# Dot products of the edge attributes and the question vector: one product-and-sum instruction of DVE a row in place of a block product, sums on ACT and a sum on DVE

## The chip, the core and the metric

The kernel runs on one core of one Trainium2 chip. The metric is the device time of one execution in microseconds (us). The engines are PE (matrix products), DVE (VectorE), ACT (ScalarE), POOL (GpSimd) and SP (the queue that issues most of the DMAs).

## The reference

Four graph layers over 3,125 nodes and 53,125 edges with 128 features, each followed by a residual sum and a layer norm. The part that the change touches is the weight of each edge in the third layer:

```python
q = _l2norm(question_emb[0], axis=0)
edge_sim = _l2norm(edge_attr, axis=1) @ q      # 53125 x 128 attributes
for _ in range(NUM_LAYERS):                    # 2
    msgs = x[src] * edge_sim[:, None]
    x_new = jax.ops.segment_sum(msgs, dst, num_segments=num_nodes)
    x = ALPHA * x + (1.0 - ALPHA) * (x_new / deg)
```

So each edge needs the dot product of its attribute row with `q`, and the row's own norm.

## The kernel before

The program has two stages. The first, up to about 700 us, turns the edge list into dense tables in HBM: for each pair of node blocks the counts of edges and the sums of `edge_sim`. The second multiplies the node features by these tables, layer by layer, mostly on PE (L817).

The first stage is a software pipeline over 26 chunks of edges, `JS = [9] + [17] * 24 + [8]`: chunk n has `JS[n]` edges in each of 125 partitions, so `JS[n]` rows of 125x128 numbers. Every engine has its own loop over i from -4 to 27, with its work for the chunks i+4 to i-3 in a fixed order written out by hand; semaphores join the loops. For the dot products a chunk passes through these steps:

- SP loads the attributes of chunk i+4 into one of two buffers, `attr_buf[n % 2]` (L358). Ahead of it SP waits at L356 until `dots_done` says that chunk n-2, which had the same buffer, is through. Behind these loads stand, in program order on the same queue, the parts of the edge lists (`edges`, L341), at n = 3 the load of the node features `xa` (L362), and at n = 26 their second load `x0` (L370), which waits for the dot products of the last chunk. The stores of finished table blocks (L349, L352) are issued by SP too, at the head of each turn.
- ACT squares and sums the rows of chunk i+3 (`squares`, L493), rows 0 to 11 first and the other five behind the work on the slots.
- DVE multiplies the whole chunk i+2 by `q_n`, in place, with one instruction (L1103), and then sums its last third, rows `w * 2 // 3` to `w`, with one `tensor_reduce` (L1108).
- ACT sums the first two thirds of the products, one activation with an accumulator a row (L543): 6 rows in the first chunk, 11 in the full ones, 5 in the last. DVE and ACT each add one to `dots_done`.
- POOL multiplies the sums by the reciprocal norms and splits the result into three bf16 parts (L436 to L440); ACT copies these (L572), DVE spreads them (L1038, `rank_chunk`), PE routes them by matmul (L672), and two turns on DVE writes one-hot matrices (`hot_block`, L1061 to L1072) from which PE builds a block of the tables (L694 to L701). ACT moves each set of blocks to SBUF (`evict`, L506 and L508), where it waits until the slot's last store to HBM is out.

In turn i DVE does `rank_chunk(i)`, `one_hot_chunk(i + 1)` (L1047 to L1053), the reciprocal of chunk i+1 (L1098), the dot products of chunk i+2, and `hot_block(i - 2)`. In the turns 1 and 2 it also splits the node features (L1113, L1116, with ACT's casts L561 and L524 between), and in turn 2 it prepares the keys of chunks 4 to 25 (`edge_part(1)`).

Of the kernel before, what the change touches and what calls it, by code (L numbers as in the profile page):

```python
# [18 lines left out]
ALU = mybir.AluOpType  # L19
ACT = mybir.ActivationFunctionType  # L20
# [3 lines left out]
AXX = mybir.AxisListType.X  # L24

D = 128
N = 3125
E = 53125
B = 125
# [12 lines left out]
JS = [9] + [17] * 24 + [8]  # L42
NC = len(JS)
# [40 lines left out]
def program(nc, x, src, dst, attr, ty2, ty9, mem, wih0, bih0, bhh0, wt, wtb, linb,  # L84
            wd, bd, wc, bc, ws, bs, quest, wmsg, bmsg, embed, wih, whh, bih, bhh, out):
    with ExitStack() as ctx:
# [383 lines left out]
        def _(act):  # L470
# [39 lines left out]
            for i in range(FIRST, LAST):  # L510
                n = i + 1
                if 0 <= n < NC:
                    act.wait_ge(S["norm_in"], n + 1)
                    if n >= 2:
                        act.wait_ge(S["recip_done"], n - 1)
                    nc.scalar.activation(normr[:, n % 2, 0:JS[n]], norm2[:, n % 2, 0:JS[n]], ACT.Sqrt).then_inc(S["norm_out"], 1)
                if 0 <= i - 3 < NB:
                    evict(i - 3, range(5, SETS))
                n = i + 3
                if 0 <= n < NC:  # L520
                    squares(n, range(0, min(12, JS[n])))
                if i == 2:
                    act.wait_ge(S["xs_rest"], 1)
                    nc.scalar.copy(xs_a[:, 1, :, :], x_t).then_inc(S["xs_mid"], 1)  # L524
                b = i - 1
                if 0 <= b < NB:
                    act.wait_ge(S["routed"], i + 1)
                    if b >= 2:
                        act.wait_ge(S["hot_full"], 2 * (b - 1))
                        act.wait_ge(S["feat_done"], b - 1)  # L530
                    for h, batch in enumerate(batches(b)):
                        nc.scalar.copy(fields(b, h), slots[:, 0:6, b % 2, batch.start:batch.stop].unsqueeze(3).to_broadcast([128, 6, len(batch), 4]))
                    nc.scalar.copy(ftab[:, b % 2, :, 0], slots[:, CTL, b % 2, :])
                    nc.scalar.copy(ftab[:, b % 2, :, 3:12], slots[:, T9, b % 2, :].unsqueeze(2).to_broadcast([128, NS, 9])).then_inc(S["slots_read"], 1)
                    act.wait_ge(S["slots_read"], b + 1)
                    nc.scalar.copy(slots[:, :, b % 2, :], zrow[:, 0:7 * NS].rearrange("p (f s) -> p f s", s=NS)).then_inc(S["slots_out"], 1)
                m = i + 2
                if 0 <= m < NC:
                    act.wait_ge(S["prod_done"], m + 1)
                    if m >= 2:  # L540
                        act.wait_ge(S["sims_done"], m - 1)
                    for j in range(JS[m] * 2 // 3):
                        last = nc.scalar.activation(attr_buf[m % 2][:, j, :], attr_buf[m % 2][:, j, :], ACT.Identity, accum_out=dots[:, m % 2, j:j + 1])  # L543
                    last.then_inc(S["dots_done"], 1)
                if 0 <= n < NC and JS[n] > 12:
                    squares(n, range(12, JS[n]))
                if i == 0:
                    act.wait_ge(S["gi"], 1)
                    act.wait_ge(S["gru_ready0"], 1)
                    for k in range(2):  # L550
                        nc.scalar.activation(gru[:, k:k + 1], gi_ps[:, k:k + 1], ACT.Sigmoid, bias=gru[:, 6 + k:7 + k]).then_inc(S["gru_rz"], 1)
                    act.wait_ge(S["gru_t"], 1)
                    nc.scalar.activation(gru[:, 4:5], gru[:, 3:4], ACT.Tanh).then_inc(S["gru_n"], 1)
                k = i
                if 0 <= k < 16:
                    if k >= 1:
                        act.wait_ge(S["wt_used"], k)
                    act.dma_start(wtr, wt[:, k * 1024:(k + 1) * 1024]).then_inc(S["wt_in"], 16)
                if i == 0:
                    act.wait_ge(S["ld_x"], 16)  # L560
                    nc.scalar.copy(xs_a[:, 0, :, :], xa[0:B, :, :]).then_inc(S["xs_hi"], 1)  # L561
                n = i + 1
                if 0 <= n < NC:
                    w = JS[n]
                    if n in (0, 4):
                        act.wait_ge(S["fields_done"], 1 + n // 4)
                    if n >= 2:
                        act.wait_ge(S["rhs_ready"], n - 1)
                    nc.scalar.copy(fq[:, n % 2, ALL:, 0:w, :], f_bf[:, :, AT[n]:AT[n + 1]].unsqueeze(3).to_broadcast([B, 4, w, 4]))\
                        .then_inc(S["fq_done"], 1)  # L570
                    act.wait_ge(S["sims_done"], n + 1)
                    nc.scalar.copy(fq[:, n % 2, 0:ALL, 0:w, :], sim3[:, n % 2, :, 0:w].unsqueeze(3).to_broadcast([B, 3, w, 4]))\  # L572
                        .then_inc(S["fq_done"], 1)
                b = i - 3
                if 0 <= b < NB:
                    act.wait_ge(S["l0_done"], b + 1)
                    nc.scalar.copy(hT[:, b * B:(b + 1) * B], acc0).then_inc(S["h_out"], 1)
                if 0 <= i - 2 < NB:
                    evict(i - 2, range(0, 5))
# [344 lines left out]
        def _(dve):  # L924
            v = nc.vector
# [149 lines left out]
            for i in range(FIRST, LAST):  # L1075
                if i == FIRST:
                    dve.wait_ge(S["ld_q"], 16)
                    step(v.tensor_tensor(q_n[:, :], q_bc[:, :], q_bc[:, :], ALU.mult))
                    step(v.tensor_reduce(q_s[:, 2:3], q_n[:, :], AXX, ALU.add))
                    v.tensor_scalar(q_s[:, 0:1], q_s[:, 2:3], 1e-24, None, ALU.max).then_inc(S["q_ssq"], 1)  # L1080
                if i == -2:
                    edge_part(0)
                    dve.wait_ge(S["q_norm"], 1)
                    step(v.reciprocal(q_s[:, 3:4], q_s[:, 1:2]))
                    step(v.tensor_scalar(q_n[:, :], q_bc[:, :], q_s[:, 3:4], None, ALU.mult))
                if 0 <= i < NC:
                    rank_chunk(i)
                if i == NC:
                    dve.wait_ge(S["nov_ps"], 1)
                    v.tensor_copy(nov_i[:, :], nov_p).then_inc(S["nov_ready"], 1)  # L1090
                if 0 <= i + 1 < NC:
                    one_hot_chunk(i + 1)
                n = i + 1
                if 0 <= n < NC:
                    dve.wait_ge(S["norm_out"], n + 1)
                    if n >= 2:
                        dve.wait_ge(S["sims_done"], n - 1)
                    v.reciprocal(rnorm[:, n % 2, 0:JS[n]], normr[:, n % 2, 0:JS[n]]).then_inc(S["recip_done"], 1)  # L1098
                n = i + 2
                if 0 <= n < NC:  # L1100
                    w = JS[n]
                    dve.wait_ge(S["square_done"], n + 1)
                    v.tensor_tensor(attr_buf[n % 2][:, 0:w, :], attr_buf[n % 2][:, 0:w, :],  # L1103
                                    q_n[:, :].unsqueeze(1).to_broadcast([B, w, D]), ALU.mult).then_inc(S["prod_done"], 1)
                    dve.wait_ge(S["prod_done"], n + 1)
                    if n >= 2:
                        dve.wait_ge(S["sims_done"], n - 1)
                    v.tensor_reduce(dots[:, n % 2, w * 2 // 3:w], attr_buf[n % 2][:, w * 2 // 3:w, :], AXX, ALU.add).then_inc(S["dots_done"], 1)  # L1108
                if i == 0:
                    memory_gru()  # L1110
                if i == 1:
                    dve.wait_ge(S["xs_hi"], 1)
                    v.tensor_tensor(x_t, xa[0:B, :, :], xs_a[:, 0, :, :], ALU.subtract).then_inc(S["xs_rest"], 1)  # L1113
                if i == 2:
                    dve.wait_ge(S["xs_mid"], 1)
                    v.tensor_tensor(xs_a[:, 2, :, :], x_t, xs_a[:, 1, :, :], ALU.subtract).then_inc(S["x_split"], 1)  # L1116
                    edge_part(1)
                if i == NC - 1:
                    step(v.tensor_scalar(lost, kq[:, :, 0], 0.0, None, ALU.is_lt))
                    step(v.scalar_tensor_tensor(rank[:, :], rank[:, :], 128.0, lost, ALU.is_ge, ALU.max))  # L1120
                    v.tensor_reduce(nov[0:B, 0:1], rank[:, :], AXX, ALU.add).then_inc(S["nov_in"], 1)
                if 0 <= i - 2 < NB:
                    hot_block(i - 2)
# [212 lines left out]
```

## Time and profile before

| | us |
|---|---|
| median of 3 runs | 1400.52 (1399.73 to 1401.71) |
| the profiled execution, its own time | 1404.26 |
| its span in the profile | 1402.1 |
| busy over the span: PE, DVE, ACT, POOL | 1166.8, 787.8, 594.3, 158.7 |
| the chain that ended last | PE 50%, DVE 37%, ACT 5%, DMA 5% |

The profiled execution is the one whose rows are read below. Its own time is 3.7 us above the median and 2.2 us above its span. A busy share over the whole span is an average of the two stages; the rows by stage tell more.

### The profile page before, as it was taken

To read this page: it belongs to the slowest core of one execution; us is meant where nothing else is said; L and a number is where in the kernel's file an instruction comes from. 1 tells how busy PE (TensorE), PEld (TensorE's weight loads), DVE (VectorE), ACT (ScalarE), POOL (GpSimd) and SP (SyncE) were. 2 spreads that over 40 slices of the span, in tenths; PEclk is the share of its full clock that TensorE was granted. 3 is DMA by queue.
4 is the path that set the end of the run, shared out by engine and by line. 5 is a ranking of instruction groups with operands and counts; after the bars stand their busy time and mean duration, and the time that the engine had idled before them with its cause. 6 is when DMAs were issued, how large, how long until landed. Compare 5 with 4: busy or idle time off the path is not lost.

```text
span 1402.1 us, 24253 instructions
## 1 busy us (share of the span) xinstructions
PE 1166.8 (83%) x9944; PEld 871.3 (62%) x9944; DVE 787.8 (56%) x951; ACT 594.3 (42%) x2258; POOL 158.7 (11%) x163
## 2 busy tenths in 40 slices
PE   0145898888888777759689999999999999999993
PEld 0134676666666565647566777777777777766772
DVE  6589999999999999988364001121000043223333
ACT  4655788879788888746401100000000000022223
POOL 1121131322222222223000000000000000000000
PEclk9967899999999999989989999999999999999997
DMA  5542656666565545326625565558888888654430
GB/s 116 130 102 92 201 214 200 215 192 223 186 229 176 210 156 203 119 94 256 249 77 161 156 205 175 171 171 299 294 301 294 307 289 306 225 153 134 138 97 19
DMA packets 130968, 264.22 MB, mean 188 GB/s; under 512 B 18992, under 2 KB 77530, under 8 KB 127828
## 3 DMA queue, kind: packets, MB, share of 16 engines
q1 hardware_dynamic: 126494, 252.87, 53.4%
q10 hardware_dynamic: 4334, 9.39, 2.8%
q8 instruction: 100, 1.64, 0.5%
q14 instruction: 40, 0.33, 0.1%
HBM read 180.63 MB, written 81.60 MB: 187 GB/s over the span
## 4 chain that ended last, share of the span: by engine, by line
PE 50%; DVE 37%; ACT 5%; DMA 5%; issue 3%; SPq 1%; ACTq 0%; DVEq 0%
PE banks L817 40%; DVE arena L1072 8%; DVE arena L1070 8%; DVE arena L1038 5%; DVE arena L1103 3%; DVE arena L1034 2%; DMA arena<-in_edge_attr 2%; DMA xa<-in_x 2%; PE banks L831 2%; DVE arena L1027 1%; PE banks L714 1%; DVE r_t L1029 1%; DMA sim_sum<-arena 1%; ACT arena L506 1%; PE gx L672 1%
## 5 line engine op out<-in xcount | busy, mean ns | idle before, releaser
L817 PE MATMUL banks<-arena 125*128 125x375 bf16 (+3 forms) x2750 | 443.8, 321 | 9.0 <-DVE arena L1132 6.4
L817 PEld LDWEIGHTS banks<-arena 125*128 125x128 bf16 (+1 forms) x2750 | 311.5, 114 | 136.1 <-DVE arena L1132 5.5
L694 PE MATMUL banks<-arena 128*128 128x375 bf16 x650 | 217.1, 348 | 85.1 <-issue 28.7
L506 ACT CAST arena<-banks 128x750 bf16<-128x750 f32 (+1 forms) x225 | 167.6, 745 | 90.5 <-PE banks L697 77.0
L598 ACT COPY arena<-banks 128x375 f32<-128x375 f32 (+1 forms) x50 | 18.5, 423 | 357.4 <-PE banks L817 357.4
L672 PE MATMUL gx<-arena 125*128 125x364 bf16 x425 | 88.9, 373 | 78.4 <-DVE arena L1038 78.4
L697 PE MATMUL banks<-arena 128*128 128x125 bf16 x650 | 150.8, 232 | 0.0
L696 PE MATMUL banks<-arena 128*128 128x125 bf16 x650 | 150.8, 232 | 0.0
L1070 DVE TENSOR_TENSOR arena<-iota,countsT 128x4992 bf16<-128x4992 bf16 (+2 forms) x50 | 138.0, 2759 | 3.2 <-PE cnt L701 3.2
L1072 DVE TENSOR_TENSOR arena<-arena,countsT 128x4992 bf16<-128x4992 bf16 (+2 forms) x50 | 137.9, 2758 | 1.7
L493 ACT ACTIVATE countsT<-arena 125x128 bf16<-125x128 f32 x425 | 124.8, 307 | 19.6 <-DMA arena<-in_edge_attr 19.6
L694 PEld LDWEIGHTS banks<-arena 128*128 128x128 bf16 x650 | 68.3, 105 | 104.0 <-issue 49.9
L817 PE MATMUL banks<-arena,xa 125*128 125x375 f32 x500 | 132.7, 425 | 0.0
L1263 DVE TENSOR_TENSOR arena<-banks,halfdeg 125x512 f32<-125x512 f32 x10 | 6.9, 691 | 210.7 <-PE banks L849 210.7
L817 PEld LDWEIGHTS banks<-arena,xa 125*128 125x128 f32 x500 | 93.4, 188 | 37.6
L672 PEld LDWEIGHTS gx<-arena 125*128 125x128 bf16 x425 | 45.0, 111 | 114.8 <-DVE arena L1038 81.3
L701 PE MATMUL cnt<-countsT,arena 128*128 128x12 bf16 x650 | 115.3, 177 | 0.0
L714 PE MATMUL banks<-arena 125*128 125x125 bf16 x1875 | 108.6, 218 | 2.2 <-ACT arena L508 2.1
L714 PEld LDWEIGHTS banks<-arena 125*128 125x128 bf16 x1875 | 106.4, 97 | 5.7 <-ACT arena L508 2.8
L436 POOL TENSOR_TENSOR simv<-dots,rnorm 125x17 f32<-125x17 f32 (+2 forms) x26 | 55.7, 2143 | 465.0 <-DVE rnorm L1098 465.0
L508 ACT COPY arena<-banks 128x375 f32<-128x375 f32 (+1 forms) x225 | 103.7, 461 | 0.0
L697 PEld LDWEIGHTS banks<-arena 128*128 128x128 bf16 x650 | 68.3, 105 | 51.7 <-issue 16.9
(215 smaller groups left out, 1496.5 us busy)
## 6 DMA issues: line engine op xcount, KB each, us to landing
arena<-sim_sum SPq DMA_DIRECT2D x50, 1562.5 KB, 6.6
arena<-count_all SPq DMA_DIRECT2D x50, 781.2 KB, 4.4
sim_sum<-arena SPq DMA_DIRECT2D x50, 562.5 KB, 2.8
arena<-in_edge_attr SPq DMA_DIRECT2D x24, 952.0 KB
count_all<-arena SPq DMA_DIRECT2D x25, 781.2 KB, 4.3
count_ctrl<-arena SPq DMA_DIRECT2D x25, 781.2 KB, 6.1
arena<-count_ctrl SPq DMA_DIRECT2D x25, 781.2 KB, 4.4
sim_sum<-arena SPq DMA_DIRECT2D x25, 437.5 KB, 2.5
```

The lines of the kernel that those rows point to most:

```text
L493: last = nc.scalar.activation(junk[:, j, :], attr_buf[n % 2][:, j, :], ACT.Square, accum_out=ssq[:, n % 2, j:j + 1])
L506: nc.scalar.copy(st_c[b % 2][:, :, lo:hi, :], ps[:, 0:hi - lo, B:3 * B].rearrange("p c (m n) -> p m c n", n=B)).then_inc(S["set_out"], 1)
L508: nc.scalar.copy(st_s[u % SLOTS_S][:, first:first + hi - lo, :], ps[:, 0:hi - lo, 0:B]).then_inc(S["set_out"], 1)
L672: last = nc.tensor.matmul(gx[:, 0:7 * KEYS].rearrange("p (f k) -> p f k", k=KEYS), lanes[:, j, :], rhs[:, :, j, :], start=False, stop=Fals ...
L694: nc.tensor.matmul(to[:, 0:3 * B].rearrange("p (k n) -> p k n", n=B), hot[:, SRC, i, :], hot[:, HI:CTL + 1, i, 0:B], start=first, stop=Fal ...
L696: nc.tensor.matmul(to[:, 0:B], hot[:, SRC, i, :], hot[:, MID, i, 0:B], start=False, stop=False, skip_group_check=True)
L697: last = nc.tensor.matmul(to[:, 0:B], hot[:, SRC, i, :], hot[:, LO, i, 0:B], start=False, stop=end, skip_group_check=True)
L701: last = nc.tensor.matmul(cnt[:, b * F:(b + 1) * F], hot[:, ALL, i, :], featc[:, b % 2, t, :], start=False, stop=False, skip_group_check=True)
L714: nc.tensor.matmul(acc0, xs_a[:, p3, s, :], st_c[b % 2][0:B, COUNT, s, :], start=(s == 0 and p3 == 0), stop=False)
L817: last = nc.tensor.matmul(to[h][:, 0:HALF[h]].rearrange("p (b n) -> p b n", n=B), lhs, piece[:, lo:hi, r, :], start=(s == 0 and p3 == 0), ...
L1070: v.tensor_tensor(hot[:, ALL:SRC + 1], numbers, field[:, ALL:SRC + 1], ALU.is_equal).then_inc(S["hot_all"], 1)
L1072: last = v.tensor_tensor(hot[:, LO:HI + 1], hot[:, ALL].unsqueeze(1).to_broadcast([128, 3, nt, 32, 4]), field[:, LO:HI + 1], ALU.mult)
```

## The change

ACT's loop over the rows of products (L537 to L544) is gone. On DVE the block product and the partial sum are replaced by one `tensor_tensor_reduce` a row: it writes the products in place as before and leaves the sum in `dots`. The last one adds two to `dots_done`, so the counts that others wait for stay the same. The semaphore `prod_done` is no longer used. The wait for `sims_done` (that POOL has read the last `dots` of this half) now stands ahead of the first row.

```diff
@@ ACT, in the loop over i
-                m = i + 2
-                if 0 <= m < NC:
-                    act.wait_ge(S["prod_done"], m + 1)
-                    if m >= 2:
-                        act.wait_ge(S["sims_done"], m - 1)
-                    for j in range(JS[m] * 2 // 3):
-                        last = nc.scalar.activation(attr_buf[m % 2][:, j, :], attr_buf[m % 2][:, j, :], ACT.Identity, accum_out=dots[:, m % 2, j:j + 1])
-                    last.then_inc(S["dots_done"], 1)
@@ DVE, in the loop over i, n = i + 2
                     dve.wait_ge(S["square_done"], n + 1)
-                    v.tensor_tensor(attr_buf[n % 2][:, 0:w, :], attr_buf[n % 2][:, 0:w, :],
-                                    q_n[:, :].unsqueeze(1).to_broadcast([B, w, D]), ALU.mult).then_inc(S["prod_done"], 1)
-                    dve.wait_ge(S["prod_done"], n + 1)
                     if n >= 2:
                         dve.wait_ge(S["sims_done"], n - 1)
-                    v.tensor_reduce(dots[:, n % 2, w * 2 // 3:w], attr_buf[n % 2][:, w * 2 // 3:w, :], AXX, ALU.add).then_inc(S["dots_done"], 1)
+                    for j in range(w):
+                        last = v.tensor_tensor_reduce(attr_buf[n % 2][:, j, :], attr_buf[n % 2][:, j, :], q_n[:, :], 1.0, 0.0,
+                                                      ALU.mult, ALU.add, dots[:, n % 2, j:j + 1])
+                    last.then_inc(S["dots_done"], 2)
```

In the changed file every line behind the removed block has a number that is smaller by eight.

DVE, one turn in the middle of the first stage, before: the end of `one_hot_chunk`, the reciprocal, the two instructions of the dot products, and the start of `hot_block`.

```order
L1053 TENSOR_REDUCE r_t<-arena 125x17 [waits dve]
L1098 RECIPROCAL rnorm<-normr 125x17 [waits sims_done,norm_out,dve]
L1103 TENSOR_TENSOR arena<-arena,q_n 125x2176 [waits square_done]
L1108 TENSOR_REDUCE dots<-arena 125x6 [waits sims_done,prod_done]
L1061 TENSOR_TENSOR countsT<-ftab,fpat 128x312 [waits hot_used,slots_out]
L1070 TENSOR_TENSOR arena<-iota,countsT 128x5376 [waits hot_used]
L1072 TENSOR_TENSOR arena<-arena,countsT 128x5376 [waits hot_all]
```

The same place now, from the end of `one_hot_chunk` to the second row of the chunk.

```order
L1045 TENSOR_REDUCE r_t<-arena 125x17 [waits dve]
L1090 RECIPROCAL rnorm<-normr 125x17 [waits sims_done,norm_out,dve]
L1098 ISA arena,dots<-arena,q_n 125x128 [waits sims_done,square_done]
L1098 ISA dots 125x1
L1098 ISA arena,dots<-arena,q_n 125x128
L1098 ISA dots 125x1
```

Each row of the chunk has become two instructions, one on 125x128 and one that writes a single column and has no tensor as its input, without a wait between them; a full chunk has 17 such pairs, 34 instructions where two stood, and `hot_block` follows behind the last.

ACT, one turn in the middle of the first stage, before: the second half of `squares` stands behind the sums of L543.

```order
L532 CAST countsT<-gx 128x336 [waits feat_done,hot_full,routed]
L532 CAST countsT<-gx 128x288
L533 CAST ftab<-gx 128x26
L534 CAST ftab<-gx 128x26x9
L536 CAST gx<-zrow 128x7x26 [waits slots_read]
L543 ACTIVATE arena,dots<-arena 125x128 [waits sims_done,prod_done]
L543 ACTIVATE arena,dots<-arena 125x128 x10
L493 ACTIVATE countsT,ssq<-arena 125x128 x5
```

The same place now.

```order
L532 CAST countsT<-gx 128x336 [waits feat_done,hot_full,routed]
L532 CAST countsT<-gx 128x288
L533 CAST ftab<-gx 128x26
L534 CAST ftab<-gx 128x26x9
L536 CAST gx<-zrow 128x7x26 [waits slots_read]
L493 ACTIVATE countsT,ssq<-arena 125x128 x5
```

ACT lost 11 accumulating activations a full chunk, 275 in all, and the wait for the product ahead of them; nothing else moved on it.

## Rows read from the trace of the kernel before

**Rows 1.** Busy time by stretch: PE, PEld, DVE, ACT, POOL; granted clock, DMA share, GB/s

```profile
150.00:200.00 50.00, 44.74 (x528) 34.83 (x525) 49.21 (x43) 42.36 (x172) 12.23 (x12) 0.86 0.59 206
...
550.00:600.00 50.00, 39.16 (x495) 29.26 (x496) 49.02 (x46) 39.19 (x154) 11.84 (x12) 0.93 0.35 139
```

**Rows 2.** The chain that ended last, loop of the first stage: start, us, what

```profile
132.86 2.37 DVE arena L1103
...
156.54 2.37 DVE arena L1103
...
582.73 2.37 DVE arena L1103
```

**Rows 3.** DVE in order of time, dot products of one chunk: start, us, what

```profile
322.28 2.36 DVE L1103 TENSOR_TENSOR arena<-arena,q_n 125x2176 f32<-125x2176 f32 x1
324.68 0.95 DVE L1108 TENSOR_REDUCE dots<-arena 125x6 f32<-125x768 f32 x1
325.55 0.31 DVE L1061 TENSOR_TENSOR countsT<-ftab,fpat 128x312 bf16<-128x312 bf16 x1
```

**Rows 4.** The chain that ended last, within the first 113 us

```profile
33.02 3.22 ACT arena L543 x22
...
37.05 23.04 DMA xa<-in_x
...
73.87 3.33 ACT arena L543 x22
...
77.58 8.62 DMA arena<-in_edge_attr
...
89.84 2.76 ACT arena L524
```

**Rows 5.** DVE in order of time, start of the program: short instructions and waits

```profile
7.05 0.68 DVE L952 MEMSET arena<- 125x9 f32 x26
...
7.97 0.29 DVE L1078 TENSOR_TENSOR q_n<-q_bc 125x128 f32<-125x128 f32 x1
...
17.49 0.22 DVE L997 SCALAR_TENSOR_TENSOR f_bf<-arena 125x60 bf16<-125x60 f32 x1
17.62 0.18 DVE L998 TENSOR_SCALAR f_bf<-arena 125x60 bf16<-125x60 f32 x1
...
18.66 1.36 DVE L1103 TENSOR_TENSOR arena<-arena,q_n 125x1152 f32<-125x1152 f32 x1
...
24.62 0.22 DVE L1098 RECIPROCAL rnorm<-normr 125x9 f32<-125x9 f32 x1 [2.88 <-ACT normr L516]
...
92.62 3.49 DVE L1116 TENSOR_TENSOR arena<-arena 125x3200 bf16<-125x3200 f32 x1 [4.42 <-ACT arena L524]
```

**Rows 6.** SP's queue in order of time: DMA issues, start and us of issuing

```profile
23.78 8.23 SPq L341 DMA_DIRECT2D arena<-in_dst  x2
36.26 0.75 SPq L358 DMA_DIRECT2D arena<-in_edge_attr  x2
37.05 0.30 SPq L362 DMA_DIRECT2D xa<-in_x  x1
...
612.07 0.30 SPq L370 DMA_DIRECT2D arena<-in_x  x1
```

**Rows 7.** ACT in order of time, two rows of the sums in L543

```profile
301.28 0.30 ACT L543 ACTIVATE arena<-arena 125x128 f32<-125x128 f32 x1
301.49 0.19 ACT L543 ACTIVATION_READ_ACCUMULATOR arena<-arena 125x1 f32 x1
301.59 0.29 ACT L543 ACTIVATE arena<-arena 125x128 f32<-125x128 f32 x1
```

**Rows 8.** DVE in order of time, the dot products of the last chunk

```profile
606.41 1.16 DVE L1103 TENSOR_TENSOR arena<-arena,q_n 125x1024 f32<-125x1024 f32 x1
```

**Rows 9.** ACT in order of time, its longest wait for a store behind the loop

```profile
630.22 0.79 ACT L506 CAST arena<-banks 128x750 bf16<-128x750 f32 x1 [11.54 <-DMA sim_sum<-arena]
```

## The prediction

> **What bounds the kernel now.** I read the busy time by stretch first. Between 150 and 600 us DVE is busy for 49.0 to 49.2 us of every 50, PE for 39 to 45 and ACT for 39 to 42 [rows 1]. The reader is to see that only DVE has no gap there. The chain that ended last says the same: its pieces in the loop are DVE instructions, and L1103 comes back at a fixed distance, 20 times from 132.86 to 582.73 [rows 2]. That is (582.73 - 132.86) / 19 = 23.68 us a turn. So in the loop each microsecond that DVE gains or loses in a turn is gained or lost by the kernel, and ACT's time is free.
>
> It isn't so at both ends. In the first 113 us the chain runs through ACT's sums (L543) and the DMAs that SP can issue only behind them: at 33.02 the sums of chunk 1, then the attributes and the node features, at 73.87 the sums of chunk 3, then the attributes of chunk 5, ACT's squares and its cast L524, for which DVE waits 4.42 us at L1116 [rows 4, 5]. Behind the loop SP stands at L370, blocked by the dot products of the last chunk; at 612.07 it issues the load of `x0` and only then the stores, and ACT waits 11.54 us for one of these until 630.22 [rows 6, 9]. The change adds work to the engine that bounds the loop and takes it away from the path at the ends, so the two have to be summed.
>
> **What goes.** A full chunk takes DVE from the start of L1103 at 322.28 to the start of L1061 at 325.55 [rows 3]: 3.27 us, the overlap of neighbours already in it. On ACT two rows of the sums start 0.31 and in the further rows 0.29 us apart (301.28, 301.59) [rows 7], so ACT is relieved of some 11 x 0.29 = 3.2 us a chunk. In the loop this is worth nothing, since ACT isn't waited for by DVE there.
>
> **What comes: p, the time of one row on DVE.** Nothing in the trace is this instruction, so I build it up. It streams 128 columns of f32 from two SBUF tensors. The nearest row is L1078, a product of exactly this shape: 0.29 us [rows 5]. Neighbours without a wait overlap: L1108, on 768 columns, starts 0.87 us ahead of its follower L1061 (324.68, 325.55) [rows 3], and 768 columns at one a cycle of 0.96 GHz, the pace to which L1103's lengths point (2.36 us for 2176 and 1.36 for 1152 columns give 0.98 ns a column), are 0.80 us, so 0.07 us are fixed. L997, on 60 columns, starts 0.13 us ahead of L998 [rows 5]: 0.0625 and again 0.07. The main instruction should take 128 x 1.04 ns + 0.07 = 0.203 us.
>
> The second one of the pair reads the sum out. Bounds for it: MEMSETs of a few columns, which like it have no tensor as their input, take 0.68 / 26 = 0.026 us each back to back [rows 5], so at the least about 0.01; at the most it doesn't overlap at all and the pair costs 0.29 us of L1078 and another 0.15. In between lies what the same pair shows on ACT: the read starts 0.21 after its ACTIVATE and the next ACTIVATE 0.10 behind the read, which is when the first has ended [rows 7]. If DVE behaves alike, the pair takes as long as its main instruction, 0.29; if the read only pays the fixed 0.07, 0.203 + 0.07 = 0.27. I take p = 0.275, near the cheaper of the two, because 0.07 was seen twice on DVE itself. A full chunk then takes 17 x 0.275 = 4.68 us in place of 3.27, 1.41 more.
>
> The Trainium skill, "Vector Engine (DVE) Microarchitecture Reference", section "Measured stream behaviour on trn2", states about 75 ns per instruction after queue overlap, for multi-step programs too. By it the pair would cost 0.133 + 0.075 + 0.076 = 0.284 us and the sum below would end at +20; the trace's 0.07 agrees with it as far as ordinary instructions go.
>
> **The start.** The first chunk's dot products begin at 18.66 [rows 5] and end after 9p at 21.1. SP then issues attributes (0.75) and L341, which holds its queue for 8.23 us [rows 6], up to 30.1. The sums of chunk 1 no longer matter: without six rows of ACT's sums (6 x 0.29) the reciprocal that waits for ACT at 24.62 [rows 5] comes at 22.9, and chunk 1 is through at 23.0 + 4.7 = 27.7, ahead of 30.1. So the load of `xa` is issued at 30.1 + 0.75 + 0.04 = 30.9 instead of 37.05 [rows 6], 6.1 us sooner, and with it its landing after 23.04 us [rows 4] and the next turn of DVE. From there DVE is continuous up to chunk 4, and its 4.42 us of waiting at L1116 go: chunk 3 is through at its start plus 4.7 instead of when ACT's sums end, and from there the attributes, the squares and L524 all end before DVE arrives. Gain at the start: 6.1 + 4.4 = 10.5 us, which p changes by nine rows only.
>
> **The loop.** On DVE's path lie chunks 3 and 4 and the 20 of [rows 2], 22 in all: 22 x (4.68 - 3.27) = +30.9 us.
>
> **The end.** The last chunk's dot products start at 606.41 [rows 8] and now end after 8 x 0.275 = 2.2, at 608.6; SP was let go at 612.07 [rows 6] by ACT, which sums behind its work on the slots. The stores, and ACT's wait that ends at 630.22 [rows 9], come 3.5 us sooner against the loop.
>
> **Sum.** -10.5 + 30.9 - 3.5 = +16.9 us. In p: 9 + 22 x 17 + 8 = 391 rows hang on it, so the change is 391p - 90.6 us; a hundredth of a microsecond in p is 3.9 us, and it is nought at p = 0.232. The span of 1402.1 becomes 1419.0. The profiled execution took 1404.26, 3.7 above the median; from the median of 1400.5 the same difference gives 1417.4 us.
>
> The waits that move cost nothing by the rows: `sims_done` stands now ahead of the first row, but POOL's work of two chunks before is a turn old by then, and L1061 behind the rows waits for ACT's slots, which ACT finishes no later than before.
>
> **Rivals.**
>
> *Dearer row (slower than I say).* The read waits until the main instruction has drained and the next main one waits for the read: 0.29 + 0.15 = 0.44, giving +81 us (1482), the outer bound. For it: it is a special program with an accumulator that must be complete. Against: ACT's pair overlaps. A milder form is that two f32 sources and an accumulator stream at half pace: 0.203 + 0.133 + 0.07 = 0.406, +68 us (1469). L1078 and L1103 have two f32 sources and run at full pace, but have no accumulator. Chance of p above 0.31: 0.22, and 0.10 of it is the half pace.
>
> The same page of the Trainium skill, "Points that are easy to get wrong", says that the instruction shape with a scalar and two non-bf16 SBUF sources halves its throughput, for want of a port for the accumulator; that rule would make the half pace true here. No row of this kernel has that shape with its accumulator in use.
>
> *Faster.* The read slips in beside its neighbours as the MEMSETs do, for 0.01 us: p = 0.21, -8.5 us (1392). The place is the loop, where a chunk would cost 3.6 us, 0.3 more than before, or 6.6 us over 22 chunks, against 11.1 and 4.0 won at the ends. It decides from p below 0.225. For it: the instruction has no input to fetch, and the fetch seems to be what most of the fixed 0.07 is. Against: on ACT the same read isn't free, 0.10. Chance 0.20.
>
> *No change.* p between 0.225 and 0.239, the two halves cancel (1398 to 1403). Chance 0.08.
>
> *ACT's relief reaches the loop.* If PE waited for ACT's evictions and DVE for PE, the turn would shrink. DVE idles under 1 us in 50 [rows 1], so there is nothing for it to win; I give it no chance of its own.
>
> **The numbers.** The forecast, p from 0.24 to 0.31 and so 1404 to 1431, has a chance of 0.50. With the rivals the range that leaves out 2 in 10 goes from p = 0.21 to p = 0.37: 1392 to 1454. Faster by over 0.2% (2.8 us, about what a measurement of this kernel can tell from no change) 0.20, within it 0.08, slower 0.72.
>
> **What would show it.** DVE busy at 49 of 50 us still, in turns of 25.1 us; pairs of L1098 that start 0.275 us apart; no L543; the load of `xa` issued at about 31 us, no wait at L1116 and SP's L370 issued about 2.2 us behind the start of the last chunk's rows. The forecast is wrong if p is off by more than 0.03, if the load of `xa` doesn't start sooner (L341's 8.23 us might stretch), or if the stage behind the loop waits for something other than the stores, so that the 3.5 us are lost.

## The result, and the profile after

| | before | after |
|---|---|---|
| median, us | 1401.33 (9 runs, 1399.73 to 1402.19) | 1398.09 (9 runs, 1395.57 to 1398.87) |
| profiled execution, own time, us | 1404.26 | 1397.13 |
| its span, us | 1402.1 | 1395.3 |
| busy: DVE, ACT, POOL, us | 787.8, 594.3, 158.7 | 796.5, 515.1, 67.3 |

The ratio is 0.9977 with a 95% interval of 0.9966 to 0.9987: 3.2 us faster (1.8 to 4.8). In a later series on one chip it was 0.9978 (0.9968 to 0.9989). The forecast was 17 us slower, 1404 to 1431 us; the sign is wrong.

DVE in order of time, the dot products of one chunk in the loop (start, us, what); these rows answer to [rows 3]:

```profile
317.07 0.23 DVE L1098 CUSTOM_DVE_ANT_0 arena<-arena,q_n 125x128 f32<-125x128 f32 x1
317.23 0.08 DVE L1098 DVE_READ_ACCUMULATOR2_ANT dots<- 125x1 f32 x1
317.23 0.29 DVE L1098 CUSTOM_DVE_ANT_0 arena<-arena,q_n 125x128 f32<-125x128 f32 x1
317.44 0.08 DVE L1098 DVE_READ_ACCUMULATOR2_ANT dots<- 125x1 f32 x1
...
320.45 0.28 DVE L1098 CUSTOM_DVE_ANT_0 arena<-arena,q_n 125x128 f32<-125x128 f32 x1
320.66 0.08 DVE L1098 DVE_READ_ACCUMULATOR2_ANT dots<- 125x1 f32 x1
320.66 0.31 DVE L1053 TENSOR_TENSOR countsT<-ftab,fpat 128x312 bf16<-128x312 bf16 x1
```

The reader is to see two things. Each read of the accumulator begins at the very time at which the next main instruction begins: it takes no place of its own. And main instructions start 0.21 us apart; from 317.23 to 320.45 there are 15 steps, 0.215 each. The chunk takes 320.66 - 317.07 = 3.59 us where it took 3.27, not the 4.68 of the forecast.

The busy time by stretch (columns as in [rows 1]) says that DVE is still what bounds the loop, and that ACT has been relieved of a sixth of its work (42.36 to 35.41 us of 50, 39.19 to 32.45):

```profile
150.00:200.00 50.00, 44.05 (x536) 35.03 (x535) 49.28 (x125) 35.41 (x136) 5.52 (x17) 0.86 0.63 211
...
550.00:600.00 50.00, 37.81 (x491) 29.43 (x490) 49.18 (x109) 32.45 (x109) 4.09 (x12) 0.93 0.34 131
```

The chain that ended last, within the first 130 us; it answers to [rows 4]. ACT's sums are gone from it, the node features are asked for at 30.84 instead of 37.05, and DVE goes on at L1108 (L1116 before) without a wait, at 84.94 in order of time instead of 92.62:

```profile
30.84 25.41 DMA xa<-in_x
...
59.75 3.45 DVE arena L1030 x2
...
85.01 3.40 DVE arena L1108
```

SP's queue, the load of `x0` and the first store behind it, and ACT's wait for a store; they answer to the last rows of [rows 6] and to [rows 9]:

```profile
606.88 0.30 SPq L370 DMA_DIRECT2D arena<-in_x  x1
607.22 14.68 SPq L349 DMA_DIRECT2D sim_sum<-arena  x3
```

```profile
625.00 0.79 ACT L506 CAST arena<-banks 128x750 bf16<-128x750 f32 x1 [7.71 <-DMA sim_sum<-arena]
```

So the two profiled executions compare like this. DVE's second split of the node features (L1108, L1116 before) starts 7.7 us sooner. In the loop 1.3 us of that are left when chunk 23 is ranked (the chain has L1030 at 599.84, L1038 stood at 601.14), since 20 turns cost 0.31 to 0.32 us more each, 6.4. The load of `x0` is issued 5.2 us sooner, another 3.9, and the wait for the store ends 5.2 us sooner. Of the span's 6.8 us some 1.6 come behind that point and aren't explained by these terms; from the end of this wait to the end of the span fourteen profiles of this case took between 769.2 and 772.8 us, so 1.6 us are within what they differ by.

### The profile page after: what moved, and what is told of

Its sections match the earlier page's. It is cut to its first block, busy times and chain, and to the rows that moved or that the text cites. A ratio compares the mean times of both kernels' runs of the same rounds, so it can differ in the third digit from the quotient of the medians.

```text
span 1395.3 us, 24477 instructions
## 1 busy us (share of the span) xinstructions
PE 1169.0 (84%) x9944; PEld 875.2 (63%) x9944; DVE 796.5 (57%) x1749; ACT 515.1 (37%) x1708; POOL 67.3 (5%) x163
## 4 chain that ended last, share of the span: by engine, by line
PE 49%; DVE 41%; DMA 3%; ACT 3%; issue 2%; SPq 1%; ACTq 0%; DVEq 0%
PE banks L809 40%; DVE arena L1064 8%; DVE arena L1062 8%; DVE arena L1030 6%; DVE arena L1098 5%; DVE arena L1026 2%; DMA xa<-in_x 2%; PE banks L823 2%; DVE arena L1019 2%; DVE r_t L1021 1%; PE banks L706 1%; DMA sim_sum<-arena 1%; ACT arena L506 1%; PE banks L864 1%; DVE arena L1039 1%
## 5 line engine op out<-in xcount | busy, mean ns | idle before, releaser
L686 PE MATMUL banks<-arena 128*128 128x375 bf16 x650 | 226.5, 361 | 94.5 <-issue 43.0
L688 PE MATMUL banks<-arena 128*128 128x125 bf16 x650 | 155.9, 240 | 0.0
L689 PE MATMUL banks<-arena 128*128 128x125 bf16 x650 | 155.9, 240 | 0.0
L686 PEld LDWEIGHTS banks<-arena 128*128 128x128 bf16 x650 | 71.2, 109 | 112.1 <-issue 67.1
L664 PE MATMUL gx<-arena 125*128 125x364 bf16 x425 | 81.2, 349 | 64.7 <-DVE arena L1030 64.7
L689 PEld LDWEIGHTS banks<-arena 128*128 128x128 bf16 x650 | 71.2, 110 | 57.2 <-issue 25.6
L664 PEld LDWEIGHTS gx<-arena 125*128 125x128 bf16 x425 | 42.1, 104 | 95.9 <-DVE arena L1030 67.6
L1030 DVE TENSOR_TENSOR arena<-arena,fq 125x2652 bf16<-125x2652 bf16 (+3 forms) x62 | 87.0, 1452 | 14.9 <-ACT fq L564 14.9
```

The costliest lines, as they stand in the source:

```text
L664: last = nc.tensor.matmul(gx[:, 0:7 * KEYS].rearrange("p (f k) -> p f k", k=KEYS), lanes[:, j, :], rhs[:, :, j, :], start=False, stop=Fals ...
L686: nc.tensor.matmul(to[:, 0:3 * B].rearrange("p (k n) -> p k n", n=B), hot[:, SRC, i, :], hot[:, HI:CTL + 1, i, 0:B], start=first, stop=Fal ...
L688: nc.tensor.matmul(to[:, 0:B], hot[:, SRC, i, :], hot[:, MID, i, 0:B], start=False, stop=False, skip_group_check=True)
L689: last = nc.tensor.matmul(to[:, 0:B], hot[:, SRC, i, :], hot[:, LO, i, 0:B], start=False, stop=end, skip_group_check=True)
L1030: last = v.tensor_tensor(rhs[:, lo:hi, 0:w, :].rearrange("p f t (a b) -> p f t a b", b=4), quads(one, 4).unsqueeze(1).to_broadcast([B, hi ...
```

## The experiments

The edit is a small table in the code of the kernel before: for each chunk the form on DVE and the number of rows that ACT sums. "rows" is one product-and-sum instruction for each row that ACT does not sum, behind a block product for those that it does; "block" is the form of before.

```diff
+FORM = ["rows" or "block" for each chunk]
+ON_ACT = [number of rows that ACT sums, for each chunk]
@@ DVE
+                    a = ON_ACT[n]
+                    if FORM[n] == "block":
...
+                    elif a:
+                        v.tensor_tensor(attr_buf[n % 2][:, 0:a, :], attr_buf[n % 2][:, 0:a, :],
+                                        q_n[:, :].unsqueeze(1).to_broadcast([B, a, D]), ALU.mult).then_inc(S["prod_done"], 1)
...
+                        for j in range(a, w):
+                            last = v.tensor_tensor_reduce(attr_buf[n % 2][:, j, :], attr_buf[n % 2][:, j, :], q_n[:, :], 1.0, 0.0,
+                                                          ALU.mult, ALU.add, dots[:, n % 2, j:j + 1])
```

My theory A after the result: the mechanism of the forecast holds, gains at both ends of the first stage against a loss in the loop, and only a row costs 0.21 us instead of 0.275. The rivals are told with each run. All of the ratios below are against the kernel before, run beside.

**A second profile of the kernel before.** No edit.

> The kernel before, unchanged, for a second profile of it. The first profiled execution took 1404.26 us while nine others had a median of 1401.33. If the first one was only unlucky at the start (the landing of the node features, the wait of 4.42 us at L1116), this one has the same turns of 23.68 us in the loop and the same stretch behind it, and differs within the first 113 us by up to 3 us. If the difference lies elsewhere, the loop or the second stage is shorter here.

1399.2 us, a single run. The turns are 23.68 us again. DVE in order of time, L1116, with the wait ahead of it in brackets:

```profile
89.50 3.49 DVE L1116 TENSOR_TENSOR arena<-arena 125x3200 bf16<-125x3200 f32 x1 [1.32 <-ACT arena L524]
```

It starts at 89.50, not at 92.62 as in [rows 5], and waits for 1.32 us where there it waited for 4.42. The executions of before differ at the start, by when the attributes of chunk 5 land: at 86.20 here ([rows 4], 77.58 + 8.62) and at 83.07 there (76.94 + 6.13). The cast L524 starts 3.5 us behind that in each of them, and the node features landed at the same time, 60.1, in both. Two of the experiments below that keep the start of before show 90.85 and 92.65. The mean of the four is 91.4; so the change's start is worth 6.5 us on the average, not the 7.7 of the two first profiles.

The expectation of up to 3 us in the first 113 us, and the same stretch behind the loop, holds only for the start. The span is 5.1 us shorter, 1397.0, of which 3.1 are the start; another 1.6 lie at the end of the first stage. Here the load of `x0` is issued at 607.38, 4.00 us behind the start of the last chunk's product at 603.38, where [rows 6, 8] have 612.07 - 606.41 = 5.66 us, and ACT's wait for the store ends 22.2 us behind that start instead of 23.8. In the first profile of before ACT's work on the slots (L532) had waited for PE until 2.7 us behind the start of that product, here until 1.0. So the first profile of before was late at both ends.

**Rows at the ends only.**

```diff
+FORM = ["block" if 5 <= n < NC - 1 else "rows" for n in range(NC)]
+ON_ACT = [JS[n] * 2 // 3 if 5 <= n < NC - 1 else 0 for n in range(NC)]
```

> One product-and-sum instruction a row only in chunks 0 to 4 and in the last one; chunks 5 to 24 as before (block product, 11 rows summed on ACT, 6 on DVE). Theory A (the change wins at both ends because SP's loads no longer wait for ACT's sums, and loses in the loop): the start gives 7.6 us, the end 4.0, the loop stays at 23.68 us a turn, together -11 to -12 us against the first profile of before and -8 to -12 in the timed ratio. Rival B (the small gain of the change is spread over the loop, and the ends give nothing that lasts): within 3 us of before.

1392.67 us, ratio 0.9928 (0.9915 to 0.9942), 10.1 us faster. Turns 23.68, the features' load at 30.58, L1116's counterpart at 84.73. Theory A; rival B, a gain spread over the loop, is out.

**Rows in the loop only.**

```diff
+FORM = ["rows" if 5 <= n < NC - 1 else "block" for n in range(NC)]
+ON_ACT = [0 if 5 <= n < NC - 1 else JS[n] * 2 // 3 for n in range(NC)]
```

> One product-and-sum instruction a row only in chunks 5 to 24; the ends as before. Theory A: 20 turns of 23.99 in place of 23.68 us, +6.2 us, all of it in the loop. Rival B: the turns are not what costs, within 2 us of before.

1406.34 us, ratio 1.0033 (1.0021 to 1.0044), 4.6 us slower, with 6.2 expected and an interval up to 6.2. The turns are 23.98 to 24.05 with one of 24.15, the features' load at 36.97. The loop does lose. With the ends' 10.1 this makes -5.5, against -3.2 measured for the whole change; the intervals of the three leave room for that.

**Rows that are only multiplied.** It leaves out every sum; `dots` holds ones.

```diff
-v.tensor_tensor_reduce(attr_buf[n % 2][:, j, :], attr_buf[n % 2][:, j, :], q_n[:, :], 1.0, 0.0, ALU.mult, ALU.add, dots[:, n % 2, j:j + 1])
+v.tensor_tensor(attr_buf[n % 2][:, j, :], attr_buf[n % 2][:, j, :], q_n[:, :], ALU.mult)
```

> As the changed kernel, but each row only multiplied (a plain product of 125x128 a row, 17 a chunk) and nothing summed; the sums are left out, dots is filled with ones once. This prices the row without the read-out of the accumulator. Theory A (the main instruction takes 0.203 us and the read-out slips in beside it for 0.01): rows start 0.20 us apart and the kernel is 391 x 0.01 = 4 us faster than the changed one. Rival C (the read-out costs its 0.07 and the main instruction only 0.14): rows 0.14 us apart and 27 us faster than the changed one.

DVE in order of time, one chunk:

```profile
314.50 3.52 DVE L1122 TENSOR_TENSOR arena<-arena,q_n 125x128 f32<-125x128 f32 x17
317.94 0.30 DVE L1065 TENSOR_TENSOR countsT<-ftab,fpat 128x312 bf16<-128x312 bf16 x1
```

17 plain products take 317.94 - 314.50 = 3.44 us, 0.202 each, as the forecast had built up for the main instruction (0.203). With sum and read-out it was 3.59. So the read-out, with whatever else the combined instruction does more, costs (3.59 - 3.44) / 17 = 0.009 us a row. The turns say the same, 23.84 against 23.99. The kernel took 1394.33 us, ratio 0.9942 (0.9928 to 0.9956), 3.8 us less than the changed one. Rival C (0.14 and 0.07) is out: it wanted 27.

**The start alone and the last chunk alone.**

```diff
+FORM = ["rows" if n < 5 else "block" for n in range(NC)]
+ON_ACT = [0 if n < 5 else JS[n] * 2 // 3 for n in range(NC)]
```

> One product-and-sum instruction a row only in chunks 0 to 4; all later chunks, the last too, as before. Theory A: the load of the node features is issued at 31 instead of 37 us and L1116 starts at about 84.9 us; before, it started at 92.6 in one execution and 89.5 in another, so this gives 4.6 to 7.7 us, in the timed ratio about -5.5. Rival D (nearly all of the gain at the ends comes from the last chunk): -1 or less.

1396.31 us, ratio 0.9958 (0.9944 to 0.9971), 5.9 us faster (4.1 to 7.8); the features' load at 30.98, L1116's counterpart at 86.06. The last chunk has the old form here, and SP's load of `x0` (the second line, from SP's queue) is again issued 4.0 us behind the start of its product, as in the second profile of before:

```profile
599.81 1.16 DVE L1109 TENSOR_TENSOR arena<-arena,q_n 125x1024 f32<-125x1024 f32 x1
603.80 0.30 SPq L374 DMA_DIRECT2D arena<-in_x  x1
```

```diff
+FORM = ["rows" if n == NC - 1 else "block" for n in range(NC)]
+ON_ACT = [0 if n == NC - 1 else JS[n] * 2 // 3 for n in range(NC)]
```

> One product-and-sum instruction a row only in the last chunk (8 rows). Theory A: SP's load of x0 is issued 2.0 us behind the start of the last chunk's rows in place of 5.7, and the stores and ACT's wait for them come 4.0 us sooner: -4.0 us. Rival E (something else is late behind the loop, so that the earlier stores only make ACT wait for PE): 0 to -1.

1397.53 us, ratio 0.9966 (0.9952 to 0.9979), 4.8 us faster (2.9 to 6.7). Its profile is of an execution with the late start (92.65), so the loop stands where it stood in [rows 8], and the end can be compared with that of the first profile of before:

```profile
608.17 0.30 SPq L374 DMA_DIRECT2D arena<-in_x  x1
```

```profile
626.57 0.79 ACT L510 CAST arena<-banks 128x750 bf16<-128x750 f32 x1 [8.00 <-DMA sim_sum<-arena]
```

The first is SP's queue, the second ACT in order of time. The load of `x0` is issued at 608.17 instead of 612.07, 3.9 us sooner, and ACT's wait for the store ends at 626.57 instead of 630.22, 3.7 sooner. But that profile was the late one of four: with the sums of the last chunk on ACT the load was issued 5.66, 4.00, 3.99 and 3.99 us behind the start of the chunk's product, and ACT's wait ended 23.8, 22.2, 22.2 and 22.2 us behind it (first and second profile of before, rows in the loop only, the start alone). With rows in the last chunk it is 1.77 and 19.8 to 20.2 us. So against three of the four profiles the end gives 2.2 us, and 2.6 against their mean; the interval of the timed runs, 2.9 to 6.7, lies above both. Rivals D and E are out by their times: both ends give their part.

**No sums on ACT, but without the combined instruction.**

```diff
+FORM = ["block"] * NC
+ON_ACT = [0] * NC
```

> No sums on ACT, but without the combined instruction: block product and one tensor_reduce over all rows of the chunk on DVE, in every chunk. It parts the two halves of the change, work taken from ACT and the cheaper form on DVE. Theory A: the gain at the ends comes from ACT's absence alone and stays for the most part (about 5 us, a chunk is 1.1 us longer there), while the loop pays 11 x 0.133 = 1.46 us a turn, turns of 25.14 us: 22 x 1.15 = 25 us slower than the changed kernel, 1423. Rival G (the gain at the ends comes from the form of the instruction): the load of the node features is issued at 37 us again, 1430 or more.

1426.52 us, ratio 1.0175 (1.0159 to 1.0191), 3.5 us above the expected 1423. Turns 25.18 us: 1.50 more than before, as DVE's chunk is 4.80 - 3.27 = 1.53 longer, so the 3.2 us a turn taken from ACT gave the loop nothing. The features' load is issued at 31.67, so the gain at the start comes from ACT's absence, not from the form of the instruction; rival G is out. What the form gives is the loop: block product and full sum take DVE 4.8 us a chunk (DVE in order of time):

```profile
330.06 2.36 DVE L1109 TENSOR_TENSOR arena<-arena,q_n 125x2176 f32<-125x2176 f32 x1
332.52 2.42 DVE L1118 TENSOR_REDUCE dots<-arena 125x17 f32<-125x2176 f32 x1
334.86 0.31 DVE L1065 TENSOR_TENSOR countsT<-ftab,fpat 128x312 bf16<-128x312 bf16 x1
```

**The best of both.** The prices now taken on DVE are 0.133 us a row in the block product (128 columns at 1.04 ns; the runs below give 0.135), 0.213 as a pair, and 0.28 in the old form's last third (0.133 and 0.87 / 6 for `tensor_reduce`). So rows that ACT sums should stay in the block, and the others should be pairs. K is the number of rows on ACT.

```diff
+FORM = ["rows"] * NC
+ON_ACT = [K if 5 <= n < NC - 1 else 0 for n in range(NC)]
```

> Ends as in the changed kernel. In chunks 5 to 24 DVE multiplies rows 0 to 10 as a block and ACT sums them, as before, while rows 11 to 16 are product and sum in one instruction a row instead of block product and tensor_reduce. Theory A, with a row at 0.133 us in the block and 0.213 us as a pair: 1.54 + 6 x 0.213 = 2.82 us a chunk in place of 3.27, turns of 23.23 us, 20 x 0.45 = 9.0 us faster than the kernel with the ends only (1392.7), so 1384. Rival F (PE or ACT is right behind DVE and takes over as the bound): turns stay above 23.5, 1389 or more.

> As the kernel with 11 rows on ACT, but with 13: each row moved costs DVE 0.08 us less and ACT 0.29 more. Theory A: 1.80 + 4 x 0.213 = 2.66 us a chunk, turns of 23.07, another 3.2 us faster, 1380. Rival F: ACT, which was busy 20.2 of 23.68 us and gets 0.6 more, is waited for; no gain over 11 rows or a loss.

> As the kernel with 13 rows on ACT, but with 15. Theory A: 2.07 + 2 x 0.213 = 2.50 us a chunk on DVE, turns of 22.90 us, 3.2 us faster than 13 rows (1378.5), 1375. Rival F (ACT takes over): ACT's work of 20.8 us a turn gets 0.6 more; turns stay at 23.05 or grow.

> In chunks 5 to 24 all 17 rows are summed on ACT, DVE only multiplies the block, 2.34 us a chunk; the ends as in the changed kernel. Theory A: turns of 22.74 us, 1372. Rival F: ACT has now 22 of 22.7 us to do, is waited for by PE (its evictions) and by SP (the next attributes), turns 23.0 or more, no faster than 15 rows.

| rows on ACT | median, us | ratio | 95% interval | turn, us |
|---|---|---|---|---|
| 11 | 1383.41 | 0.9869 | 0.9854 to 0.9885 | 23.23 |
| 13 | 1378.47 | 0.9832 | 0.9817 to 0.9847 | 23.05 |
| 15 | 1375.81 | 0.9820 | 0.9806 to 0.9834 | 22.93 |
| 17 | 1380.47 | 0.9847 | 0.9831 to 0.9863 | 22.73, then 22.7 to 24.2 |

DVE in order of time with 11 rows on ACT, a chunk of 313.70 - 310.93 = 2.77 us:

```profile
310.93 1.56 DVE L1113 TENSOR_TENSOR arena<-arena,q_n 125x1408 f32<-125x1408 f32 x1
312.40 0.30 DVE L1121 CUSTOM_DVE_ANT_0 arena<-arena,q_n 125x128 f32<-125x128 f32 x1
...
313.70 0.31 DVE L1065 TENSOR_TENSOR countsT<-ftab,fpat 128x312 bf16<-128x312 bf16 x1
```

With blocks of 11, 13, 15 and 17 rows the next instruction starts 1.47, 1.74, 2.01 and 2.28 us behind the block's start, 0.135 us a row. Turns came within 0.03 us of what the prices gave up to 15 rows. With 17 rival F came true, no faster than 15 rows: the waits from 150 to 550 us (engine and line, whom it waited for: us in total, times, longest) name ACT as the one that PE now waits for, 17 times:

```profile
PE banks L698 <- ACT xa L581: 46.5, 17, 4.8
```

With 15 rows the same wait is:

```profile
PE banks L698 <- ACT xa L581: 5.8, 6, 1.7
```

L581 is ACT's copy of the first layer's result, which stands behind the longer sums in ACT's order (L577 before). It isn't the evictions that rival F named: PE's wait for these (L512) was 13.3 us with 17 rows and 11.1 with 15. 15 rows on ACT, 1375.81 us, is the best version run: 25 us faster than before.

**The changed kernel again.**

> The changed kernel again, for a second profile and a ratio on the same chip as the others of this call. Theory A: L1108 starts at 84.9 us, turns of 23.99, stores issued 2.0 us behind the last chunk's rows. The profiled executions of before started L1116 at 92.6, 89.5, 90.9 and 92.7 us; if the changed kernel's start varies less, the ratio depends on how late before happens to be: 0.996 to 0.998.

1398.69 us (11 runs) against 1400.97 (16 runs), ratio 0.9978 (0.9968 to 0.9989). The turns were 23.98 to 24.05 with one of 24.16, L1108 at 84.94 as in the first profile, the load of `x0` at 607.00.

## Why the prediction was wrong

*What bounds the kernel:* right. DVE binds the loop before and after, ACT's relief is worth nothing there, and the two ends hang on when SP is let go. The runs with the ends alone, the loop alone, the start alone and the last chunk alone show the two parts apart.

*What goes, 3.27 us a chunk:* right.

*The main instruction, 0.203 us:* right; 0.202 measured for a plain row. It was built with 1.04 ns a column, where the two lengths that the text names give 0.98; the blocks of 11 to 17 rows give 1.05.

*The read-out of the sum:* **this is the step that failed.** "if the read only pays the fixed 0.07, 0.203 + 0.07 = 0.27. I take p = 0.275, near the cheaper of the two". It pays 0.009, measured as the difference to a plain row; p is (320.66 - 317.07) / 17 = 0.211 in this chunk. In my own formula 391 rows hang on p, so the 0.064 are 25 us of error. The lower bound of the text, about 0.01, was right there, drawn from the MEMSETs, which like the read have no tensor as input. That its size fits so well is luck: the row gives 0.026 us a MEMSET of nine columns, and the text does not say how 0.01 follows. I passed the bound over for a fixed cost that had been seen twice, but both times on instructions that do read a tensor, and for the pair on ACT, another engine. That the read is cheap because it fetches no tensor fits both rows, but no run varied it. The prediction's own rival "Faster" named this mechanism, at a chance of 0.20; its time, 1392, was missed too, by 6 us, because the ends gave less than its 11.1 and 4.0.

*The start, 10.5 us:* the mechanism right, the size too large. The load of `xa` was issued at 30.84 with 30.9 forecast, and the wait at L1116 went. But the load took 25.41 us instead of 23.04. The attributes of chunk 4, which run beside it, are now issued 9.9 us behind it (at 40.73) instead of 12.5 us behind it (49.54 in the trace of before); that the longer landing is due to this neighbour is only argued. The parts of L341 ahead of it are a rival: SP ends their issue 0.85 us ahead of the load now and 5.0 us before. No run separates the two. By the formula with p = 0.211 DVE should have been some 10 us ahead at L1116; it was 7.7, and 6.5 against the mean of four executions of before, since the 4.42 us of waiting that I took as fixed were 1.3 to 4.4 in them.

*The loop, +30.9 us:* measured +0.31 to +0.32 us a turn, some 7 us over the 22 chunks; nothing but p was off.

*The end, -3.5 us:* the mechanism right, the size too large. At p = 0.211 the formula gives 4.0, and -3.7 to -3.9 came out against the one profile on which it was built. In three others the old form lets SP go 4.0 us behind the start of the last chunk's product, not 5.66, and the gain is 2.2 us, 2.6 against the mean of the four.

*The sum:* 391 x 0.211 - 90.6 = -8.1 us. The two profiles differ by 6.8, the medians by 3.2. The first profile of before was 1.2 us late at the start and 1.2 us late at the end, against the means of four. With these means the terms are -6.5 for the start, +6.4 for the loop and -2.6 for the end, together -2.7 us, which is within 0.5 us of the medians. The formula's -8.1 had 3.9 us too much at the start and 1.4 at the end.

*The rivals:* the dearer row and the half pace are refuted by the 0.215 us steps. The Trainium skill, "Vector Engine (DVE) Microarchitecture Reference", section "Points that are easy to get wrong", names a halved throughput for an instruction shape with two non-bf16 SBUF sources and an accumulator; this custom instruction has two f32 sources and an accumulator and runs at full pace, 0.202 us without and 0.211 with its sum. Whether it has the shape of which the page speaks no trace shows. The same page, "Measured stream behaviour on trn2", states about 75 ns after queue overlap for multi-step programs; the trace agrees for the main instruction, 0.202 - 0.135 = 0.07, and not for the read-out, which costs 0.009 us; the measurement decides.

## What to carry to other kernels

Where an operation isn't in the trace, bound it by rows that are like it in what may make the cost: the read of an accumulator was nearer to a MEMSET than to a product, and neither of the first two fetches a tensor. Ask how many instances hang on an unknown price (here 391) and where the sign turns (0.232) before choosing a value; where the bounds lie on both sides of that point, the forecast is a matter of that one price. Take a second profile of the kernel before you read a term of a few microseconds from one: both ends of this one were late by more than a microsecond. And a price per row, once measured, tells the better mix: the best mix won 25 us where the whole change won 3. By the ratios about 10 of these come from the two ends in the new form, 8 from giving the new instruction only those rows of the loop that `tensor_reduce` had summed, and 7 from moving four more rows a chunk to ACT.

## What the runs showed of the hardware that I had not expected

- Accumulator reads on DVE start with the next main instruction and cost 0.009 us each; on ACT the same pair takes 0.29 us [rows 7].
- POOL's first instruction of a chunk (L436, 125x17) had a median of 2.27 us before and 0.36 us after. Before, it ran beside DVE's block product of 2.36 us; now it runs beside 17 short ones. The runs with 11, 13, 15 and 17 rows on ACT vary the block alone: at 1.56, 1.83, 2.10 and 2.36 us of DVE's block the same instruction had medians of 1.47, 1.74, 2.00 and 2.27 us. Beside the `tensor_reduce` of 2.42 us in the run with no sums on ACT, which has one tensor as its input, POOL's instructions took 0.20 to 0.26 us. So POOL is held off while one long two-tensor instruction of DVE runs. Nobody waits for it, so it is worth nothing here, but POOL's busy time fell from 158.7 to 67.3 us: 46.5 us less are this instruction, and 51.7 less are L447, which had run 2.95 us beside DVE's L1070 of 2.97 and now takes 0.29 beside the short rows. The Trainium skill, "SBUF — State Buffer", section "SBUF: two separate sides", states that a DVE instruction with two SBUF inputs and a GpSimd one that reads SBUF take the shared pair in turn, each for its whole length; by that rule the wait would be as long as the DVE instruction ahead, and the medians agree.
- The start of before varies by 3.1 us between executions, by when the attributes of chunk 5 land, as ACT's squares and cast L524 stand behind them; L1108 of the changed kernel was at 84.94 in both of its profiles, where L524 had ended over 2 us ahead of it.
